# First attention of a four-stage kernel: input in two transfers, statistics of four batches ahead of the other twelve

## What was changed

X comes in two transfers, batches 0 to 3 first; the identity, the padded weights and the first context batch follow, then batches 4 to 15, then the other weights. VectorE takes the moments of batches 0 to 3, waits for their power on GpSimd, normalises batch 0, and only then takes the moments of the other twelve. GpSimd's power becomes two instructions, of 4 and of 12 columns. VectorE waits for the remaining weights behind the moments. TensorE waits for the identity and the padded weights ahead of its first transposes, and for the other five transfers ahead of its first projections. Ahead of normalising batch 2, in unit 3, VectorE waits for the second power.

```diff
+        ld_p, ld_x0 = sem("ld_p"), sem("ld_x0")
...
         def _(sp):
-            sp.dma_start(X[:, :, :], io["x"].rearrange("b t d -> t b d")).then_inc(ld_x, 16)
-            sp.dma_start(c.ident[:, :], io["c_ident"]).then_inc(ld_w, 16)
-            sp.dma_start(w_pad[:, :, :], io["l_w0_pad"]).then_inc(ld_w, 16)
+            x_in = io["x"].rearrange("b t d -> t b d")
+            sp.dma_start(X[:, 0:QUAD, :], x_in[:, 0:QUAD, :]).then_inc(ld_x0, 16)
+            sp.dma_start(c.ident[:, :], io["c_ident"]).then_inc(ld_p, 16)
+            sp.dma_start(w_pad[:, :, :], io["l_w0_pad"]).then_inc(ld_p, 16)
+            sp.dma_start(ctx_in[:, 0, :], io["ctx_1024"][0]).then_inc(ld_ctx[0], 16)
+            sp.dma_start(X[:, QUAD:, :], x_in[:, QUAD:, :]).then_inc(ld_x, 16)
             sp.dma_start(b_pad[:, :, :], io["l_b0_pad"]).then_inc(ld_w, 16)
             for n, w in enumerate(("Wv", "Wo")):
                 sp.dma_start(w_raw[:, n, :], io["L0_xattn_" + w]).then_inc(ld_w, 16)
-            for b in range(2):
-                sp.dma_start(ctx_in[:, b, :], io["ctx_1024"][b]).then_inc(ld_ctx[b], 16)
+            sp.dma_start(ctx_in[:, 1, :], io["ctx_1024"][1]).then_inc(ld_ctx[1], 16)
             sp.dma_start(bv_all[:, :], io["L0_xattn_bv"].partition_broadcast(P)).then_inc(ld_w, 16)
             sp.dma_start(bo_all[:, :], io["L0_xattn_bo"].partition_broadcast(P)).then_inc(ld_w, 16)
...
         def _(pool):
-            ln_rstd_pool(pool, c, ln_step, rstd_done)
+            pool.memset(c.minus_half[:, :], -0.5).then_inc(rstd_done, 1)
+            pool.wait_ge(rstd_done, 1)
+            for n, at in enumerate((slice(0, QUAD), slice(QUAD, B))):
+                pool.wait_ge(ln_step, n + 1)
+                pool.tensor_tensor(c.rstd[:, at], c.vareps[:, at], c.minus_half[:, at], ALU.pow).then_inc(rstd_done, 1)
...
         def _(dve):
-            dve.wait_ge(ld_x, 16)
-            ln_stats_dve(dve, c, stats_done, ln_step, X)
-            dve.wait_ge(ld_w, 16 * 7)
+            def moments(first, last):
+
+                for b in range(first, last):
+                    dve.bn_stats(c.stats[:, b, :], X[:, b, :]).then_inc(stats_done, 1)
+                dve.wait_ge(stats_done, first + last)
+                for b in range(first, last):
+                    dve.bn_aggr(c.meanvar[:, b, :], c.stats[:, b, :]).then_inc(stats_done, 1)
+                dve.wait_ge(stats_done, 2 * last)
+                dve.tensor_scalar(c.vareps[:, first:last], c.meanvar[:, first:last, 1], LN_EPS, None, ALU.add)\
+                   .then_inc(ln_step, 1)
+
+            dve.wait_ge(ld_x0, 16)
+            moments(0, QUAD)
             dve.wait_ge(rstd_done, 2)
...
             stage(0, 0)
+            dve.wait_ge(ld_x, 16)
+            moments(QUAD, B)
+            dve.wait_ge(ld_w, 16 * 5)
             dve.wait_ge(vones, 2)
...
+                        if isinstance(i, int) and i == 3:
+                            dve.wait_ge(rstd_done, 3)
                         stage(b + 1, 1 - pb)
...
         def _(pe):
-            pe.wait_ge(ld_w, 16 * 7)
+            pe.wait_ge(ld_p, 16 * 2)
...
             transposes(0, 0)
+            pe.wait_ge(ld_w, 16 * 5)
```

## The program it belongs to

```python
def _layernorm(x, axis=-1, eps=1e-05):
    m = jnp.mean(x, axis=axis, keepdims=True)
    v = jnp.var(x, axis=axis, keepdims=True)
    return (x - m) / jnp.sqrt(v + eps)

def _L0_xattn_ref(query, key, value, Wq, bq, Wk, bk, Wv, bv, Wo, bo):
    # 16 heads of depth 8, D = 128
    q = _split_heads(query @ Wq + bq)
    k = _split_heads(key @ Wk + bk)
    v = _split_heads(value @ Wv + bv)
    logits = jnp.einsum('bhqd,bhkd->bhqk', q, k) / jnp.sqrt(jnp.float32(DEPTH))
    attn = jax.nn.softmax(logits, axis=-1)
    out = jnp.einsum('bhqk,bhkd->bhqd', attn, v)
    out = out.transpose(0, 2, 1, 3).reshape(B, S, D_MODEL)
    return out @ Wo + bo

# x and ctx_1024: (16, 128, 128) float32
x = x + _L0_xattn_ref(_layernorm(x), ctx_1024, ctx_1024, ...)   # first attention: the change is here
x = x + _L0_ffn_ref(_layernorm(x), ...)                          # experts
x = x + _L1_xattn_ref(_layernorm(x), ctx_1024, ctx_1024, ...)    # second attention
x = x + _L1_ffn_ref(_layernorm(x), ...)                          # six layers of local attention and FFN
return x
```

## Baseline

| | before |
|---|---|
| time, median of 3 runs | 2133.21 us (2130.26 to 2137.32) |
| the profiled execution's own time | 2132.29 us |
| its span in the trace | 2130.5 us |
| busy share PE / PEld / DVE / ACT / POOL | 87% / 62% / 77% / 65% / 70% |
| mean granted clock of TensorE | 0.946 |
| DMA, mean over the span | 45 GB/s |

### Its profile

The page is one execution under the profiler, slowest core; times in us unless marked ns, Lnnn a source line. Parts: engine busy times, 40 slices in busy tenths (PEclk is TensorE's granted clock), DMA queues, the critical chain, the costliest instruction groups (busy, mean ns, idle before and its releaser), DMA issues.

```text
span 2130.5 us, 71958 instructions
## 1 busy us (share of the span) xinstructions
PE 1855.3 (87%) x30452; PEld 1315.9 (62%) x30452; DVE 1650.8 (77%) x2699; ACT 1381.2 (65%) x2428; POOL 1494.7 (70%) x715
## 2 busy tenths in 40 slices
PE   6992480748999999999999999999999999999996
PEld 4662250525666766666766666676676766666675
DVE  6883013458888888888888988888888888888884
ACT  3660120226777777777777777777777777777774
POOL 0002305038888888888888888888888888888893
PEclk9995695759999999999999999999999999999999
DMA  1001232012221112211122111221111211111111
GB/s 41 8 4 34 68 100 64 0 60 64 55 53 36 40 43 63 55 37 39 34 71 53 39 37 35 75 52 37 34 41 49 74 39 35 40 35 41 41 41 26
DMA packets 122702, 95.70 MB, mean 45 GB/s; under 512 B 43809, under 2 KB 112802, under 8 KB 122402
## 3 DMA queue, kind: packets, MB, share of 16 engines
q1 hardware_dynamic: 120354, 87.11, 16.1%
q0 software_dynamic: 2048, 4.20, 0.7%
HBM read 29.39 MB, written 5.24 MB: 16 GB/s over the span
## 4 chain that ended last, share of the span: by engine, by line
PE 58%; ACT 13%; DVE 3%; issue 3%; POOL 2%; DMA 0%; SPq 0%; DVEq 0%; POOLq 0%; ACTq 0%
PE d_psQK L1484 16%; PE d_psM L1581 8%; PE d_psV L1547 6%; PE d_psV L1496 5%; PE d_psT L1526 4%; PE d_psS L1567 4%; PE d_psT L1505 3%; PE d_psT L1516 3%; PE d_psM L1619 3%; ACT L1386 3%; ACT d_gate L1386 3%; ACT d_qT L1365 2%; ACT d_sq L1355 2%; PE d_psM L1606 2%; PE d_psT L1547 2%
## 5 line engine op out<-in xcount | busy, mean ns | idle before, releaser
L1093 POOL TENSOR_TENSOR d_rn<-d_ss,d_mhalf 128x16 f32<-128x16 f32 x192 | 559.4, 2914 | 59.7 <-DVE d_ss L1202 58.3
L1085 POOL TENSOR_TENSOR d_ts<-d_raw,d_tab 128x1024 f32<-128x1024 f32 x192 | 503.6, 2623 | 65.3 <-ACT d_raw L1335 65.2
L1113 POOL TENSOR_TENSOR d_sd<-d_sd,d_rden 128x512 f32<-128x512 f32 x192 | 322.4, 1679 | 105.8 <-DVE d_rden L1179 105.8
L1484 PE MATMUL d_psQK<-d_w_qkv,d_xsT 128*128 128x512 f32 x768 | 378.2, 615 | 4.1 <-ACT d_xsT L1322 2.4
L1194 DVE TENSOR_TENSOR d_tc<-d_psQK,d_tab 128x1024 f32<-128x1024 f32 x192 | 234.9, 1223 | 109.3 <-ACT d_raw L1335 109.1
L1335 ACT ACTIVATE d_raw<-d_psQK 128x1024 f32<-128x1024 f32 x192 | 196.8, 1025 | 105.0 <-PE d_psQK L1484 103.9
L1202 DVE TENSOR_REDUCE d_ss<-d_sq 128x16 f32<-128x1024 f32 x192 | 233.1, 1214 | 13.3 <-ACT d_sq L1355 13.2
L1186 DVE SCALAR_TENSOR_TENSOR d_qr<-d_rn,d_rs 128x1024 f32<-128x1024 f32 x192 | 234.7, 1223 | 6.4 <-POOL d_rn L1093 6.4
L1209 DVE TENSOR_TENSOR d_rs<-d_tc,d_ts 128x1024 f32<-128x1024 f32 x192 | 233.8, 1218 | 0.6 <-POOL d_ts L1085 0.3
L1355 ACT ACTIVATE d_sq<-d_raw 128x1024 f32<-128x1024 f32 x192 | 202.7, 1056 | 4.7 <-ACT d_raw L1335 0.4
L1496 PE MATMUL d_psV<-d_w_qkv,d_xsT 128*128 128x512 f32 x384 | 202.9, 610 | 0.0
(11 more groups left out here) (193 smaller groups left out, 4353.8 us busy)
## 6 DMA issues: line engine op xcount, KB each, us to landing
d_vm<-d_v SPq DMA_DIRECT2D x384, 64.0 KB, 2.2
d_vs<-d_v SPq DMA_DIRECT2D x384, 64.0 KB, 2.1
d_w_qkv<-in_L_ffn_Wqkv SPq DMA_DIRECT2D x36, 256.0 KB
b_w<-in_L_ffn_W SPq DMA_DIRECT2D x16, 256.0 KB, 3.2
d_w<-in_l_w SPq DMA_DIRECT2D x18, 192.0 KB
d_w_o<-in_l_wo SPq DMA_DIRECT2D x12, 256.0 KB
d_xs<-d_Y SPq DMA_DIRECT2D x48, 64.0 KB, 2.1
d_xs<-d_Y SPq DMA_DIRECT2D x48, 56.0 KB, 2.1
```

What stands on the lines that cost most here:

```text
L1085: pool.tensor_tensor(ts[:, i % 2, :, :].rearrange("p (a h) d -> p a h d", a=2), raw[:, i % 2, :, :].rearrange("p (a h) d -> p a h d", a=2) ...
L1093: pool.tensor_tensor(rn[:, i % 2, :], ss[:, i % 2, :], mhalf[:, :], ALU.pow).then_inc(rn_done, 1)
L1113: pool.tensor_tensor(e, e, rden[:, i % 2, :].unsqueeze(2).to_broadcast([P, UH, KEYS]), ALU.mult)\
L1484: mm = pe.matmul(psQK[:, qk, :], xsT[:, n % 2, :], w_qkv[:, l % 2, at:at + UH * DH], start=True, stop=True)
```

## Measured

Change in run time: -0.34%.

| | before | after |
|---|---|---|
| time, median of 8 runs each | 2132.35 us | 2126.35 us |
| ratio | | 0.9966 (95% interval 0.9951 to 0.9982) |
| span of the profiled execution | 2130.5 us | 2125.8 us |
| the mark: GpSimd's first instruction of the expert stage | 163.43 us | 158.11 us |
| span behind the mark | 1967.1 us | 1967.7 us |

The medians differ by 6.0 us. The ratio is that of the means and stands for a saving of 0.34%, 7.2 us of 2132.35, with an interval from 3.8 to 10.4 us. The measured ratio lies just past the 0.3% bound, on the side that was given a chance of 0.2, and its interval lies on both sides of the bound.

A forecast was written before the change was run, and what follows sets the result against it. The prediction took the serial run-up, then the last weight's landing at about 12 us, to bound the first projections: from 16.94 to about 12.2, 4.7 us saved, nothing added later, giving 2128.5 us, range 2124 to 2133.

The forecast's parts named there:

- 0.3% bound: Whole kernel: forecast saving of 0.22% lies below this bound; chances were faster 0.2, within 0.3% 0.74, slower 0.06.
- the run-up counts in full: First stage onward: whatever the run-up saves moves the whole rest forward, 4.7 us saved and nothing added later.
- the chain of batch 0: Run-up, from landing of X's first quarter through statistics, power, normalising, transposing and copying: forecast to end at 8 to 11 us.
- The last weight: Run-up: last weight lands at about 12 and gates the projections, which move from 16.94 to about 12.2 us.
- The limit: Unit 0: the last weight gates; VectorE's other twelve batches, about 3.3 us, finish by 13, before the first projected tile.
- The clock, the rival that was named: Later stretches: shifted start changes the granted clock, ten more microseconds of half-clock matmul work, near 2138 us; slower given 0.06.

## Review

### Why the prediction was right about the time, and wrong about what holds up the first unit

**The main cause.** The kernel became faster because only four of sixteen batches now stand on the serial path ahead of the first transposes. From the landing of X to the first copied transposes the kernel before needs 3.19 us of statistics, 1.17 us of aggregation, 2.91 us of power on GpSimd and the normalising, transposing and copying behind them; after the change the first three are 0.87, 0.38 and 1.02 us, 5.00 us less in sum. With X again in one transfer, but statistics and power still split, the first projection started 5.01 us earlier than before, and the first stage ended 4.84 us earlier, against 5.32 us for the whole change (the end of the stage is read at GpSimd's first instruction of the next one). With the two transfers, but all sixteen batches in one go, it ended 1.57 us later than before. So nearly the whole effect belongs to the split of the statistics and the power, and the early quarter of X adds half a microsecond at the end of the stage (1.09 us at the first key copy). One part of the change was not tested alone: the waits for the weights moved behind the normalising and the transposes. With X in one transfer the last weight landed at 11.1 us (issued at 7.17, 3.9 us to land) and batch 0 was normalised at 10.26, so the old waits would have cost that kernel about 0.8 us, by an estimate from these rows.

**That the run-up counts in full.** The prediction took it that the pipeline behind the run-up moves as a whole. It nearly does: the first key copy came 5.77 us earlier and the end of the stage 5.32 us. With the kernel before held up by fourteen more powers (41.61 us), the stage's end moved by 41.63 us and the time by 39.1 (31.8 to 46.3), which agrees with one to one but does not measure it to a few microseconds.

**Where the chain of batch 0 ends.** Forecast 8 to 11 us, measured 7.90, just ahead of the range. The quarter of X landed at 3.68, earlier than the 4.5 to 5 that was assumed, and the power of four columns took 1.02 us, inside the bounds of 0.7 and 2.9. The sum of the forecast leaves out the 0.36 us between the aggregation and the power (11.97 to 12.33 before), in which VectorE adds epsilon to the variances; this is small beside the width of the range.

**The last weight: the term that was mis-sized.** The prediction had it land at about 12 and so the projections start at 12.2, 4.7 us earlier than before. It landed at 10.5 and they started at 10.54, 6.40 us earlier. The forecast added half a microsecond for one more transfer to the old issue at 7.30 and kept the old 4.2 us to landing. Both were too long: it was issued at 7.01 and took 3.5 us, so some 0.8 of the 1.5 us lie in the issue and 0.7 in the landing. With X in one piece (1 MB) the identity behind it needed 2.19 us to issue, behind the quarter 0.49 us; the issue behind the other 768 KB took 1.47 us, and the gain still paid for the extra transfer. Transfers from this one queue did not land in the order of their issue: Wv, issued at 4.73 behind the 768 KB of X, landed 3.9 us later at 8.6, ahead of those 768 KB, issued at 2.75 and complete at 9.42. The Trainium skill, "DMA: Bandwidth & Descriptors", section "Queues, rings and completion order", says that completion is not FIFO per issuing engine. The trace agrees, by the landings of 8.6 and 9.42.

**The limit: the step that failed.** The prediction held that the last weight would gate unit 0 and that VectorE would be through with the twelve other batches, by 13, before the first projected tile was ready. VectorE did come free at 12.98, though its 3.3 us of work took 3.56. But the keys and queries of unit 0 were projected at 12.19, since the last weight had landed 1.5 us earlier than forecast, so the order was reversed, and VectorE copied the first keys only at 12.93 (records overlap slightly). That is 0.74 us behind the projections, against 0.12 in the kernel before (18.58 to 18.70), and so 0.63 of the 6.40 us were lost again at once. VectorE's twelve batches began at 9.42, after 2.70 us of waiting for the rest of X. With batches 4 to 15 issued behind all weights the projections began 0.93 us earlier still, but the rest of X landed at 12.29 instead of 9.42, and the key copy came 2.87 us and the stage's end 2.46 us later: unit 0 waits for the rest of X and VectorE's work on it, not for the last weight. No run shows what a shorter work of VectorE would give, or one placed behind the first key copy.

The two misses work against each other: the early weight adds 1.7 us to the forecast saving of 4.7, the key copy takes 0.63 back and the rest of the stage 0.45, which leaves 5.32 us at its end. That the forecast came so near is in part luck.

**The clock, the rival that was named.** A loss of ten microseconds by a shifted clock did not come: from the end of the first stage to the end of the program the trace before took 1967.1 us and the trace after 1967.7. In the first stage the shift did change where TensorE's clock falls, and the rows show 0.3 us of it: the last projection of the stage took 0.80 us after the change at a granted clock of 0.50, and 0.49 before at 1.00.

**What stays open.** The ratio of the means stands for 7.2 us (3.8 to 10.4), the medians differ by 6.0, and the rows of the first stage show 5.32, which lies inside the interval, so no further gain is shown. The time from the end of the first stage to the end of the program was 1967.1 us before and 1967.7 after the change. With X in one transfer again it was 1973.5, with all sixteen batches in one go 1970.3, with batches 4 to 15 behind all weights 1966.3 and with fourteen more powers 1968.9, with the same instructions in all six; this spread of 7.2 us covers the difference, and whether the true saving is above or below 0.3% is not settled.

### What to carry to other kernels

In a serial run-up, cut the work of the first tile out of the work for all tiles: what counts is how much stands between the landing of the input and the first step of the pipeline, and here the split of the statistics and of the power kept 4.84 of the 5.32 us without the early quarter of the transfer. That quarter brought the chain of batch 0 forward by 3.9 us (from 11.78 to 7.90) and the end of the stage by only 0.5, as other limits took over. Then look for where the deferred work goes and when its input lands: it sits on an engine that the first unit needs soon, and here it took back 0.6 us of the gain. To judge a change of five microseconds in a kernel whose later stages spread by seven, read a mark at the end of the changed stage from the traces, and use the times only as a check.

### What the runs showed of the hardware

The power on GpSimd costs by the column: 1.02 us for 4 columns of 128 partitions, 2.27 for 12 and 2.91 for 16, about 0.16 us a column on top of 0.39 by the line through these three.

At the start TensorE's durations are those of the lower clock, though the clock column reads 1.00. In the kernel after (timeline of TensorE, then stretches):

```profile
20.38 1.11 PE L382 MATMUL a_psPT<-ident,a_pr 128*128 128x128 f32 x4
...
25.49 0.60 PE L382 MATMUL a_psP<-ident,a_pr 128*128 128x128 f32 x4
...
167.10 1.09 PE L648 MATMUL b_psT<-ident,b_xn 128*128 128x128 f32 x4 [10.13 <-DVE b_xn L539]
```

```profile
15.00:22.00 7.00, 6.53 (x50) 5.40 (x50) 5.44 (x9) 1.91 (x3) 0.34 (x1) 1.00 0.03 9
...
163.00:172.00 9.00, 3.91 (x16) 3.13 (x16) 4.19 (x16) 0.87 (x2) 2.80 (x1) 0.50 0.29 95
```

Four transposes of the same shape took 1.11 us at 20.38 and 1.09 us at 167.10, where the column reads 0.50 (1.2 GHz), but 0.60 us at 25.49. So by their durations the first units ran at the lower level. The transposes of this shape went from 1.06 us at 21.29 to 0.66 at 24.99 in the kernel after, and from 1.04 us at 27.06 to 0.66 at 30.74 in the kernel before. The Trainium skill, "TensorE: Matmul & The Clock Gate", section "What's actually happening", says that the default state is throttled and activity releases the throttle. The durations here agree, with 1.11 us falling to 0.60; the column at the span's start does not show it.
